# A graph-attention kernel on eight cores: early codes on ScalarE, entity sums first, and a plan with its own steps for each block (8-10-14-20-12)

## The chip, the cores and the metric

The kernel runs on all 8 cores of one Trainium2 chip. Each core computes 1,024 of the 8,192 rows, with no exchange between cores. The metric is the device time in microseconds (us) of the slowest core. Each core has TensorE (PE in the profile, with its weight loads as PEld), VectorE (DVE), ScalarE (ACT), GpSimd (POOL) and SyncE (SP), which here only issues transfers.

## What is computed

One graph-attention layer over x (8192 x 64), an adjacency matrix adj (8192 x 8192, int32, 0 or 1, sparse) and 8192 entity embeddings (64 wide):

```python
h = jnp.maximum(_layernorm(x, axis=-1), 0.0)
Wh = h @ W;  We = entity_embs @ W
scores = (Wh @ a1)[:, None] + (We @ a2)[None, :]
e = jnp.where(scores > 0, scores, 0.2 * scores)
e = jnp.where(adj > 0, e, -9e15)
attention = softmax(e, axis=1)
x = x + elu(attention @ entity_embs + h)
```

## The kernel before, in words

A core's adjacency slab comes in 64 tiles of 128 entities x 1024 rows, 512 KB each. Tile c needs, in this order: its transfer into one of 8 slots (`adj_slots`, queue SP; tile c is issued only when tile c-8 has been coded, L249), a **code** (`codes`, bf16, made from the int32 tile by ScalarE at L329 or by VectorE at L508, in one of 28 slots), a **count** on TensorE (L738 and L743, which add up what is needed to find a softmax shift for each row), a **mask** (the block's shift is added to the code, on GpSimd at L294 or on VectorE at L553), an **exponent** (VectorE, L566), an exponential (**weights**, ScalarE, L359, in one of 8 slots) and two matrix products: features (L772, each step) and denominators (L785, every second step for two tiles). "Step s" below is the work on tile s after its code: mask, exponent, weights, features. VectorE may run at most 8 steps ahead of L785, since the exponent waits for a free weights slot.

The 64 tiles are grouped in blocks (`BLOCKS`). All tiles of a block must be counted before its first mask: then comes a chain `found` (ScalarE, L335 and L340), `levels` (TensorE, L752), four small VectorE steps (L522 to L535, `shift_chain`), `spread` (TensorE, L758), `shift_rows` (ScalarE, L346), and the first mask. `compare_shifts` (VectorE, L543) gives the difference of two blocks' shifts, and `ratio` (ScalarE, L354) its exponential, for which ScalarE waits in place right after `shift_rows`. After a block, its sums are copied (L365, L580), turned (L794, L799), merged on VectorE (L597 to L606), and the running sums scaled on GpSimd (L300).

Every engine runs its program strictly in the order written. That order is set by tables: `CODE_STEP[c]` is the step in which code c is made (-1: before step 0), `CODES_BY` says by which engine (A is ScalarE, D is VectorE), `MASKS_ON` who makes the mask (P is GpSimd), `COUNT_STEP` when it is counted, and constants such as `FIND_AT` and `ROWS_AT` say how many steps ahead of a block's first step a part of the chain stands.

Before step 0 there is a setup: layer norm, the entity scores `s2` (VectorE and GpSimd, L413 to L418 and L279), the row `u_rows` (TensorE, L709), the extremes (L457 to L469, L716, L719), the ladder of bins (`climb`, L473), and the sum over all entities (`sum_entities`, L699, eight groups of two matmul passes each), which `average` (L572) uses.

Of the kernel before, what the change touches and what calls it, by code (L numbers as in the profile page):

```python
# [15 lines left out]
NJ = M // P  # L16
# [6 lines left out]
PARTS = 4  # L23
JP = NJ // PARTS

BLOCKS = [8, 10, 14, 16, 16]
ADJ_SLOTS, CODE_SLOTS, W_SLOTS = 8, 28, 8

HP = JP // 2
POOL_PRODS = [2 * JP, 2 * JP + HP, 3 * JP + HP]  # L30
ENT_SUMS = [4, 6]

FIND_AT, LEVELS_AT, CHAIN_AT, SPREAD_AT, ROWS_AT = 7, 7, 4, 5, 3
CHAIN = 3
# [10 lines left out]
NB = len(BLOCKS)  # L47
# [3 lines left out]

CODE_STEP = [-1, -1, -1, -1, -1, -1, -1, -1, -1, -1, -1, 0, 0, 0, 0, 0, 0, 0, 2, 2, 5, 6, 6, 6, 7, 9, 9, 9, 9, 9,
             9, 10, 10, 14, 14, 14, 15, 15, 16, 16, 18, 19, 19, 19, 19, 20, 24, 24, 25, 26, 26, 27, 27, 29, 29,
             31, 31, 32, 34, 35, 36, 36, 37, 39]
# [28 lines left out]
def build_program():  # L85
# [7 lines left out]
    with ExitStack() as es:  # L93
# [163 lines left out]
        @block.gpsimd  # L257
        def _(pool):

            pool.memset(ident[:, :], 0.0).then_inc(pool_step, 1)  # L260
            pool.memset(ones[:, :], 1.0).then_inc(ones_ready, 1)
            pool.memset(parity[:, :], 1.0).then_inc(pool_step, 1)
            pool.wait_ge(pool_step, 1)
            pool.affine_select(out=ident[:, :], in_=ident[:, :], compare_op=ALU.not_equal, fill=1.0,
                               base=0, pattern=[[-1, P]], channel_multiplier=1).then_inc(ident_ready, 1)
            pool.memset(ones_bf[:, :], 1.0).then_inc(ones_ready, 1)
            pool.memset(zeros_bf[:, :], 0.0).then_inc(ones_ready, 1)
            pool.wait_ge(pool_step, 2)
# [12 lines left out]

            pool.wait_ge(rstd_ready, 1)
            pool.tensor_tensor(base[:, :, :], xc[:, :, :], wide(rstd[:, :]), ALU.mult).then_inc(pool_step, 1)
            pool.tensor_scalar(x_less[:, :, :], xs[:, :, :], -1.0, None, ALU.add).then_inc(x_less_ready, 1)
            pool.wait_ge(pool_step, 3)
            pool.tensor_scalar(base[:, :, :], base[:, :, :], 0.0, None, ALU.max).then_inc(pool_step, 1)

            for s in range(NJ):
                b = BLOCK_OF[s]
                if MASK_ON_POOL[s]:  # L290
                    pool.wait_ge(shift_row_ready, b + 1)
                    wait_coded(pool, s)
# [3 lines left out]
                if b > 0 and s == min(FIRST[b] + SCALE_AT, FIRST[b + 1] - 1):  # L296

                    pool.wait_ge(merged, b)
                    pool.wait_ge(ratio_ready, b)
                    pool.tensor_tensor(sums[:, :, :], sums[:, :, :], wide(ratio[:, b % 2, :]), ALU.mult  # L300
                                       ).then_inc(scaled, 1)
                if s == NJ - 4:


                    pool.wait_ge(bare_ready, 1)
                    pool.wait_ge(ent_mean_ready, 1)
                    pool.tensor_tensor(bare_part[:, :, :],
                                       ent_mean[:, :].rearrange("p (o f) -> p o f", o=1).to_broadcast([P, NT, F]),
                                       wide(bare[:, :]), ALU.mult).then_inc(pool_step, 1)
                    pool.wait_ge(pool_step, 5)  # L310
                    pool.tensor_tensor(base[:, :, :], base[:, :, :], bare_part[:, :, :], ALU.add).then_inc(base_ready, 1)

        @block.scalar
        def _(act):
# [52 lines left out]
            for c in codes_at(-1):  # L367
                if CODE_ON_ACT[c]:
                    make_code(c)
                if c == FIRST[1] - 1:  # L370
                    find_levels(0)
                if c == CHAIN_AFTER:
                    copy_shifts(0)
            for s in range(NJ):
                b = BLOCK_OF[s]
                ahead = FIRST[b + 1] - s if b + 1 < NB else NJ
                make_weights(s)
                if ahead == FIND_AT:
                    find_levels(b + 1)
                if ahead == ROWS_AT:  # L380
                    copy_shifts(b + 1)
# [13 lines left out]
        def _(dve):  # L395
# [223 lines left out]
            mask(0)  # L619
            for s in range(NJ):  # L620
                b = BLOCK_OF[s]
                ahead = FIRST[b + 1] - s if b + 1 < NB else NJ
                if s + 1 < NJ and ahead != 1:
                    mask(s + 1)
                if ahead == CHAIN_AT - 1:
                    shift_chain(b + 1, 1)
                make_exponent(s)
                if ahead == CHAIN_AT:
                    shift_chain(b + 1, 0)
                if ahead == CHAIN_AT - 1:  # L630
                    shift_chain(b + 1, 2)
# [7 lines left out]
                if s == FIRST[b] + 2 and b + 2 < NB:
                    climb(b + 2)  # L640
                if b > 0 and s == FIRST[b] + COPY_AT:
                    copy_dens(b - 1)
                if b > 0 and s == FIRST[b] + MERGE_AT:
                    merge(b - 1)
# [41 lines left out]
        def _(pe):  # L686
# [123 lines left out]
                    count(c)  # L810
            for s in range(NJ):
                b = BLOCK_OF[s]
                ahead = FIRST[b + 1] - s if b + 1 < NB else NJ
                if s == NJ - 1:
                    sum_weights(s)
                sum_features(s)
                if ahead == LEVELS_AT:
                    levels(b + 1)
                if ahead == SPREAD_AT:
                    spread_shifts(b + 1)  # L820
# [25 lines left out]
```

## Time and profile before

| | us |
|---|---|
| median of 3 runs (lowest, highest) | 178.64 (177.57, 179.27) |
| the profiled execution | 177.92 |
| its span on the slowest core (core 6) | 176.4 |
| spans of the eight cores | 171.4 to 176.4 |
| TensorE busy | 140.2 (79%) |
| VectorE busy | 146.0 (83%) |
| ScalarE busy | 124.3 (70%) |
| GpSimd busy | 94.9 (54%) |
| main DMA queue, share of 16 engines | 64.3% |

The profiled execution takes 177.92 us, 1.5 more than the span from first to last instruction of its slowest core. All times below count from that span's start. An engine's row carries in brackets how long it was idle before, and on what.

### The profile page before, as it was taken

How to read it: one execution, taken by the hardware profiler on the slowest of the kernel's cores; microseconds unless marked ns; L12 is line 12 of the kernel's file. 1: busy time of each engine (PE TensorE's matmuls, PEld its weight loads, DVE VectorE, ACT ScalarE, POOL GpSimd, SP SyncE). 2: the span in 40 equal slices, each digit the busy share in tenths (PEclk: the TensorE clock that was granted, in tenths of full speed). 3: DMA queues.
4: the chain of work that ended last, by engine and by line, in shares of the span. 5: the costliest groups of instructions: out<-in, count | busy, mean ns of one | idle time of the engine just before them, and what ended most of it. 6: DMA issues, size and time to landing. Idle time of an engine off the chain costs nothing.

```text
span 176.4 us, 3117 instructions; the slowest of 8 cores (171.4 to 176.4 us)
## 1 busy us (share of the span) xinstructions
PE 140.2 (79%) x864; PEld 45.9 (26%) x864; DVE 146.0 (83%) x198; ACT 124.3 (70%) x136; POOL 94.9 (54%) x81
## 2 busy tenths in 40 slices
PE   0493974138499689799699988999999999999950
PEld 0333532113113133321324122333222223222120
DVE  0699667379938899797999999989999999999254
ACT  3133312637888299996999989999499979688411
POOL 3049600093000899422998830699796499796000
PEclk9999699955557999999999999999999999999998
DMA  6899993899999999999999997992000000000001
GB/s 126 211 293 312 361 289 138 293 260 302 337 321 348 338 324 319 322 348 292 298 298 311 349 342 265 311 374 99 0 0 4 2 0 0 0 4 2 0 2 59
DMA packets 10321, 36.39 MB, mean 206 GB/s; under 512 B 1216, under 2 KB 1472, under 8 KB 10304
## 3 DMA queue, kind: packets, MB, share of 16 engines
q1 hardware_dynamic: 10224, 36.18, 64.3%
q8 instruction: 7, 0.11, 0.3%
q14 instruction: 10, 0.08, 0.2%
q10 hardware_dynamic: 80, 0.02, 0.0%
HBM read 35.93 MB, written 0.26 MB: 205 GB/s over the span
## 4 chain that ended last, share of the span: by engine, by line
PE 51%; DMA 24%; issue 10%; DVE 7%; ACT 5%; DVEq 1%; SPq 0%; ACTq 0%
PE acc L772 26%; DMA adj_slots<-adj 20%; PE dens L785 13%; PE spread L743 5%; DMA ent_sb<-ent 4%; ACT weights L359 2%; ACT codes L329 2%; PE acc L699 2%; PE u_rows L709 1%; DVE codes L508 1%; PE acc L799 1%; PE dens L794 1%; DVE shift_diff L543 1%; PE spread L758 1%; DVE ladder L473 1%
## 5 line engine op out<-in xcount | busy, mean ns | idle before, releaser
L294 POOL TENSOR_TENSOR codes<-codes,shift_rows 128x512 int32<-128x512 int32 x56 | 77.8, 1424 | 50.8 <-ACT shift_rows L346 50.8
L566 DVE SCALAR_TENSOR_TENSOR weights<-u_rows,v_cols,codes 128x1024 f32<-128x1024 f32 x64 | 79.1, 1273 | 0.3 <-DVE codes L553 0.2
L359 ACT ACTIVATE weights<-weights,bias_cols 128x1024 f32<-128x1024 f32 x64 | 71.2, 1141 | 10.4 <-DVE weights L566 10.0
L772 PE MATMUL acc<-weights,ent_sb 128*64 128x512 f32 x256 | 67.8, 629 | 8.3 <-ACT weights L359 8.1
L329 ACT ACTIVATE codes<-adj_slots 128x1024 bf16<-128x1024 int32 x40 | 40.8, 1046 | 11.6 <-DMA adj_slots<-adj 11.6
L785 PE MATMUL dens<-weights,ones 128*32 128x512 f32 x256 | 35.0, 619 | 0.0
L772 PEld LDWEIGHTS acc<-weights,ent_sb 128*64 128x64 f32 x256 | 16.1, 140 | 45.9 <-issue 44.7
L508 DVE TENSOR_SCALAR codes<-adj_slots 128x1024 bf16<-128x1024 int32 x24 | 21.8, 927 | 3.5 <-DMA adj_slots<-adj 3.5
L743 PE MATMUL spread<-codes,ladder 128*64 128x512 bf16 x128 | 21.3, 420 | 2.3 <-DVE codes L508 2.2
L699 PE MATMUL acc<-ent_sb,ones 128*128 128x512 f32 x16 | 10.2, 782 | 2.1 <-DMA ent_sb<-ent 2.1
L738 PE MATMUL spread<-ones_bf,ladder 128*64 128x1 bf16 x80 | 7.8, 179 | 4.5 <-ACT codes L329 2.5
L743 PEld LDWEIGHTS spread<-codes,ladder 128*64 128x64 bf16 x128 | 7.7, 117 | 10.6 <-issue 8.4
L785 PEld LDWEIGHTS dens<-weights,ones 128*32 128x32 f32 x256 | 5.1, 108 | 20.0 <-issue 19.5
L279 POOL TENSOR_TENSOR weights<-ent_sb,wa 128x512 f32<-128x512 f32 x3 | 5.0, 1682 | 8.8 <-DMA ent_sb<-ent 8.8
L738 PEld LDWEIGHTS spread<-ones_bf,ladder 128*64 128x64 bf16 x80 | 5.2, 113 | 14.4 <-issue 14.0
L553 DVE TENSOR_TENSOR codes<-codes,shift_rows 128x1024 int16<-128x1024 int16 x8 | 6.6, 830 | 1.6 <-ACT shift_rows L346 1.6
L300 POOL TENSOR_TENSOR sums<-sums,ratio 128x512 f32<-128x512 f32 x4 | 4.2, 1044 | 5.9 <-DVE sums L606 3.3
L580 DVE COPY dens_sb<-dens 128x512 f32<-128x512 f32 x5 | 3.4, 686 | 4.5 <-PE dens L785 4.4
L346 ACT ACTIVATE shift_rows<-spread 128x1024 bf16<-128x1024 f32 x5 | 5.1, 1016 | 2.0 <-PE spread L758 2.0
L473 DVE TENSOR_TENSOR ladder<-s,edges 128x1024 bf16<-128x1024 f32 (+3 forms) x5 | 6.1, 1226 | 0.0
L365 ACT ACTIVATE acc_sb<-acc 128x512 f32<-128x512 f32 x5 | 2.9, 581 | 4.1 <-PE acc L772 4.1
L699 PEld LDWEIGHTS acc<-ent_sb,ones 128*128 128x128 f32 x16 | 3.9, 266 | 6.1 <-issue 6.0
(100 smaller groups left out, 82.9 us busy)
## 6 DMA issues: line engine op xcount, KB each, us to landing
adj_slots<-adj SPq DMA_DIRECT2D x64, 512.0 KB, 10.3
ent_sb<-ent SPq DMA_DIRECT2D x4, 512.0 KB, 7.9
xs<-x SPq DMA_DIRECT2D x1, 256.0 KB, 3.3
out<-result SPq DMA_DIRECT2D x2, 128.0 KB, 1.8
params_sb<-params ACTq DMA_DIRECT2D x1, 16.5 KB, 3.5
```

The lines of the kernel that those rows point to most:

```text
L294: pool.tensor_tensor(slot, slot, shift_rows[:, b % 2, :].bitcast(I32), ALU.add).then_inc(masked_pool, 1)
L329: nc.scalar.activation(codes[:, c % CODE_SLOTS, :], adj[:, c % ADJ_SLOTS, :], ACT.Sign, bias=-1.0, scale=2.0).then_inc(coded_act, 1)
L359: nc.scalar.activation(w, w, ACT.Exp, bias=bias_cols[:, s:s + 1]).then_inc(weights_ready, 1)
L473: dve.tensor_tensor(ladder[:, FIRST[b]:FIRST[b + 1], :], s2[:, FIRST[b]:FIRST[b + 1]].rearrange("p (c o) -> p c o", o=1).to_broadcast([P, ...
L508: dve.tensor_scalar(codes[:, c % CODE_SLOTS, :], adj[:, c % ADJ_SLOTS, :], 1.0, 0.0, ALU.min, ALU.max).then_inc(coded_dve, 1)
L553: dve.tensor_tensor(slot, slot, shift_rows[:, b % 2, :].bitcast(I16), ALU.add).then_inc(masked_dve, 1)
L566: dve.scalar_tensor_tensor(out=weights[:, s % W_SLOTS, :], in0=u_rows[:, :], scalar=v_cols[:, s:s + 1], in1=codes[:, s % CODE_SLOTS, :], o ...
L699: return pe.matmul(ent_sum_ps, ones[:, :], ent[:, g * per:(g + 1) * per, :].rearrange("p c f -> p (c f)"), start=(g == 0), stop=(g == NJ / ...
L738: last = pe.matmul(totals_ps[h * BINS:(h + 1) * BINS, :], ladder[:, c, :], column, start=(c == signed[0]), stop=(c == signed[-1]))
L743: last = pe.matmul(counts[h * BINS:(h + 1) * BINS, :], ladder[:, c, :], codes[:, c % CODE_SLOTS, h * BANK:(h + 1) * BANK], start=first, st ...
L772: last = pe.matmul(acc[b % 2][h * F:(h + 1) * F, :], ent[:, s, :], weights[:, s % W_SLOTS, h * BANK:(h + 1) * BANK], start=(s == FIRST[b]) ...
L785: last = pe.matmul(dens[b % 2][32 * g:32 * (g + 1), :], ones[:, 0:32], weights[:, (s - 1 + k) % W_SLOTS, h * BANK:(h + 1) * BANK], start=( ...
```

## The change

- `BLOCKS` goes from 8-10-14-16-16 to 8-10-14-20-12.
- The first 8 codes are all made by ScalarE (before: five of them), and the assignment of the others changes: 42 codes on ScalarE and 22 on VectorE, where 40 and 24 were. Masks: 6 on VectorE, 58 on GpSimd, where 8 and 56 were; all 32 of the last two blocks are on GpSimd.
- `ENT_SUMS` is [6, 6]: six groups of entity sums stand ahead of `u_rows`, none between it and the extremes.
- Each constant of the chain and of the block's end is now a list with a number for each block, and `CODE_STEP` is new.

```diff
-BLOCKS = [8, 10, 14, 16, 16]
+BLOCKS = [8, 10, 14, 20, 12]
-ENT_SUMS = [4, 6]
+ENT_SUMS = [6, 6]
-FIND_AT, LEVELS_AT, CHAIN_AT, SPREAD_AT, ROWS_AT = 7, 7, 4, 5, 3
+FIND_AT = [0, 5, 7, 5, 9]
+LEVELS_AT = [0, 5, 7, 5, 9]
+CHAIN_AT = [0, 4, 5, 4, 5]
+CHAIN_END_AT = [max(at - 1, 0) for at in CHAIN_AT]
+COMPARE_AT = [max(at - 2, 1) for at in CHAIN_AT]
+SPREAD_AT = [0, 4, 5, 4, 5]
+ROWS_AT = [0, 3, 3, 3, 3]
-COPY_AT, TURN_AT, MERGE_AT, SCALE_AT = 2, 2, 5, 9
-CHAIN_AFTER = 8
+COPY_AT = [1, 2, 6, 3, 0]
+TURN_AT = [1, 2, 7, 4, 0]
+MERGE_AT = [3, 8, 17, 8, 0]
+SCALE_AT = [0, 57, 59, 46, 12]
+CLIMB_AT = [0, 0, 3, 4, 9]
+CHAIN_AFTER, ROWS_AFTER = 9, 8
-CODES_BY = ("AADAADDA" "ADAAADAAAA" "AADDDDADADAAAA" "AADADDDAADAAAAAA" "ADDDADDADAAAADDA")
-MASKS_ON = ("DDPPDPPD" "PPPPPPPPPP" "PPPPPPPPPPPPDP" "PPPPPPPPPPPPPPPP" "DPPPPPPPPDPPPPDP")
+CODES_BY = ("AAAAAAAA" "AADAADADAA" "AADDADAADADAAA" "AADDDDAAAADADADDDAAA" "DADDAAAAADDA")
+MASKS_ON = ("DPPDDDPP" "PPPPPPPPPP" "DPPPPPPPPPDPPP" "PPPPPPPPPPPPPPPPPPPP" "PPPPPPPPPPPP")
+def ahead_of(s, at):
+    return [k for k in range(1, NB) if FIRST[k] - at[k] == s]
+def behind(s, at):
+    return [k for k in range(NB - 1) if FIRST[k + 1] + at[k] == s]
```

In `CODE_STEP`, codes 13 to 17 move from step 0 to step 2, code 38 from step 16 to 15, codes 42 and 43 from 19 to 24, codes 44 to 51 from steps 19 to 27 all to step 26.

**TensorE, the setup.** This is the start of TensorE's program before: four groups of entity sums, `u_rows`, two groups, the extremes (`dens<-ident,extremes`), their spread, the last two groups.

```order
L699 MATMUL acc<-ent_sb,ones 128x512 x4
L709 MATMUL u_rows<-ident,s1x 128x128 x8
L699 MATMUL acc<-ent_sb,ones 128x512 x2
L716 MATMUL dens<-ident,extremes 1x128 x3
L719 MATMUL dens<-tops,ones 128x3
L699 MATMUL acc<-ent_sb,ones 128x512 x2
```

And this is the same place in the changed kernel:

```order
L721 MATMUL acc<-ent_sb,ones 128x512 x6
L731 MATMUL u_rows<-ident,s1x 128x128 x8
L738 MATMUL dens<-ident,extremes 1x128 x3
L741 MATMUL dens<-tops,ones 128x3
L721 MATMUL acc<-ent_sb,ones 128x512 x2
```

Two groups moved from behind `u_rows` to ahead of it, so that nothing stands between `u_rows` and the extremes.

**ScalarE, from the first code to step 3.** Before: five early codes, the first block's `found`, one code, `shift_rows`, one code, weights 0, then six codes ahead of weights 1.

```order
L329 ACTIVATE codes<-adj_slots 128x1024 x5
L335 ACTIVATE totals_sb<-spread 128x1
L340 ACTIVATE found<-spread,totals_sb 128x512
L329 ACTIVATE codes<-adj_slots 128x1024
L346 ACTIVATE shift_rows<-spread 128x1024
L329 ACTIVATE codes<-adj_slots 128x1024
L359 ACTIVATE weights<-weights,bias_cols 128x1024
L329 ACTIVATE codes<-adj_slots 128x1024 x6
L359 ACTIVATE weights<-weights,bias_cols 128x1024
```

In the changed kernel:

```order
L351 ACTIVATE codes<-adj_slots 128x1024 x8
L357 ACTIVATE totals_sb<-spread 128x1
L362 ACTIVATE found<-spread,totals_sb 128x512
L351 ACTIVATE codes<-adj_slots 128x1024
L368 ACTIVATE shift_rows<-spread 128x1024
L351 ACTIVATE codes<-adj_slots 128x1024
L381 ACTIVATE weights<-weights,bias_cols 128x1024
L351 ACTIVATE codes<-adj_slots 128x1024 x2
L381 ACTIVATE weights<-weights,bias_cols 128x1024 x2
L351 ACTIVATE codes<-adj_slots 128x1024 x3
L381 ACTIVATE weights<-weights,bias_cols 128x1024
```

Eight codes now stand ahead of `found`, and of the six behind weights 0 only two are left there; three stand behind weights 2.

**VectorE, steps 14 to 19.** `weights<-u_rows,v_cols,codes` is an exponent. Before, from the exponent of step 15 on: codes 36 and 37, exponent 16, code 38, then `shift_diff`.

```order
L566 SCALAR_TENSOR_TENSOR weights<-u_rows,v_cols,codes 128x1024
L535 TENSOR_TENSOR shift<-shift_pos,shift_neg 128x8
L508 TENSOR_SCALAR codes<-adj_slots 128x1024 x2
L566 SCALAR_TENSOR_TENSOR weights<-u_rows,v_cols,codes 128x1024
L508 TENSOR_SCALAR codes<-adj_slots 128x1024
L543 TENSOR_TENSOR shift_diff<-shift 128x8
L566 SCALAR_TENSOR_TENSOR weights<-u_rows,v_cols,codes 128x1024 x3
```

In the changed kernel, from the exponent of step 14 on: exponent 15, codes 34 to 37, `shift_diff`, exponents 16 and 17.

```order
L586 SCALAR_TENSOR_TENSOR weights<-u_rows,v_cols,codes 128x1024
L555 TENSOR_TENSOR shift<-shift_pos,shift_neg 128x8
L586 SCALAR_TENSOR_TENSOR weights<-u_rows,v_cols,codes 128x1024
L528 TENSOR_SCALAR codes<-adj_slots 128x1024 x4
L563 TENSOR_TENSOR shift_diff<-shift 128x8
L586 SCALAR_TENSOR_TENSOR weights<-u_rows,v_cols,codes 128x1024 x2
```

`shift_diff` moved from behind code 38 to behind code 37, and code 38 left VectorE for ScalarE.

## Rows read from the trace of the kernel before

**Rows 1.** The page's head: the span

```profile
span 176.4 us, 3117 instructions; the slowest of 8 cores (171.4 to 176.4 us)
```

**Rows 2.** Windows (stretch, length, busy us per engine, granted clock, DMA share, GB/s)

```profile
26.00:31.00 5.00, 2.46 (x26) 1.42 (x26) 3.88 (x10) 1.29 (x3) 0.00 (x0) 1.00 0.35 139
...
40.00:53.00 13.00, 10.00 (x48) 2.91 (x50) 9.72 (x12) 10.83 (x14) 1.15 (x1) 0.50 0.99 318
...
119.00:169.00 50.00, 49.92 (x309) 12.96 (x306) 44.98 (x52) 38.58 (x39) 35.85 (x28) 1.00 0.03 10
```

**Rows 3.** Waits of the transfer queue's engine (waiting for VectorE's codes): total, times, longest

```profile
SPq L231 <- DVE codes L508: 17.5, 9, 10.4
```

**Rows 4.** Timelines of VectorE and ScalarE in the setup (start, duration, [idle before])

```profile
28.09 1.89 DVE L508 TENSOR_SCALAR codes<-adj_slots 128x1024 bf16<-128x1024 int32 x3
20.12 0.21 DVE L463 TENSOR_REDUCE extremes<-s 128x1 f32<-128x64 f32 x1
26.84 1.06 ACT L329 ACTIVATE codes<-adj_slots 128x1024 bf16<-128x1024 int32 x1 [3.95 <-DMA adj_slots<-adj]
```

**Rows 5.** Chain of work that ended last: start us, us, what

```profile
30.94 0.70 ACT found L340
33.87 12.72 DMA adj_slots<-adj
50.89 0.21 PE spread L752 x4
52.99 0.16 DVE shift L535
70.09 11.81 DMA adj_slots<-adj
84.16 1.13 ACT weights L359
85.42 1.05 PE acc L772 x4
86.47 1.89 PE spread L743 x16
108.74 0.61 PE spread L758 x8
```

**Rows 6.** Timeline of VectorE around step 16 (start, duration, [idle before])

```profile
82.07 0.69 DVE L508 TENSOR_SCALAR codes<-adj_slots 128x1024 bf16<-128x1024 int32 x1 [1.12 <-DMA adj_slots<-adj]
82.68 1.26 DVE L543 TENSOR_TENSOR shift_diff<-shift 128x8 f32<-128x8 bf16 x1
```

**Rows 7.** Timeline of TensorE: setup and the first feature product

```profile
16.28 2.55 PE L709 MATMUL u_rows<-ident,s1x 128*128 128x128 f32 x16 [3.30 <-DVE s1x L448]
21.63 0.81 PE L716 MATMUL dens<-ident,extremes 128*1 128x128 f32 x6
40.16 1.98 PE L772 MATMUL acc<-weights,ent_sb 128*64 128x512 f32 x4 [3.09 <-ACT weights L359]
```

**Rows 8.** Timeline of TensorE: steps 26 and 32, and two late steps

```profile
106.52 2.12 PE L772 MATMUL acc<-weights,ent_sb 128*64 128x512 f32 x8 [0.75 <-ACT weights L359]
118.06 1.02 PE L772 MATMUL acc<-weights,ent_sb 128*64 128x512 f32 x4
162.79 1.94 PE L772 MATMUL acc<-weights,ent_sb 128*64 128x512 f32 x8
165.66 1.08 PE L772 MATMUL acc<-weights,ent_sb 128*64 128x512 f32 x4
```

**Rows 9.** The page's costliest groups: count, busy us, mean ns, idle before

```profile
L294 POOL TENSOR_TENSOR codes<-codes,shift_rows 128x512 int32<-128x512 int32 x56 | 77.8, 1424 | 50.8 <-ACT shift_rows L346 50.8
L566 DVE SCALAR_TENSOR_TENSOR weights<-u_rows,v_cols,codes 128x1024 f32<-128x1024 f32 x64 | 79.1, 1273 | 0.3 <-DVE codes L553 0.2
L346 ACT ACTIVATE shift_rows<-spread 128x1024 bf16<-128x1024 f32 x5 | 5.1, 1016 | 2.0 <-PE spread L758 2.0
```

**Rows 10.** Transfers of the adjacency tiles, from issue to landing

```profile
DMA to landing us min/median/max: 4.8/10.3/18.7
```

More of the change, by code:

```diff
@@ L49 @@
 assert FIRST[-1] == NJ and all(n % 2 == 0 for n in BLOCKS)
-CODE_STEP = [-1, -1, -1, -1, -1, -1, -1, -1, -1, -1, -1, 0, 0, 0, 0, 0, 0, 0, 2, 2, 5, 6, 6, 6, 7, 9, 9, 9, 9, 9,
-             9, 10, 10, 14, 14, 14, 15, 15, 16, 16, 18, 19, 19, 19, 19, 20, 24, 24, 25, 26, 26, 27, 27, 29, 29,
-             31, 31, 32, 34, 35, 36, 36, 37, 39]
-CODES_BY = ("AADAADDA" "ADAAADAAAA" "AADDDDADADAAAA" "AADADDDAADAAAAAA" "ADDDADDADAAAADDA")
-MASKS_ON = ("DDPPDPPD" "PPPPPPPPPP" "PPPPPPPPPPPPDP" "PPPPPPPPPPPPPPPP" "DPPPPPPPPDPPPPDP")
+CODE_STEP = [-1, -1, -1, -1, -1, -1, -1, -1, -1, -1, -1, 0, 0, 2, 2, 2, 2, 2, 3, 4, 6, 6, 7, 7, 7, 9, 9, 10, 10,
+             10, 10, 10, 12, 13, 15, 15, 15, 15, 15, 16, 17, 20, 24, 24, 26, 26, 26, 26, 26, 26, 26, 26, 27, 28,
+             30, 31, 31, 33, 36, 39, 39, 41, 41, 41]
+CODES_BY = ("AAAAAAAA" "AADAADADAA" "AADDADAADADAAA" "AADDDDAAAADADADDDAAA" "DADDAAAAADDA")
+MASKS_ON = ("DPPDDDPP" "PPPPPPPPPP" "DPPPPPPPPPDPPP" "PPPPPPPPPPPPPPPPPPPP" "PPPPPPPPPPPP")
 CODE_ON_ACT = [by == "A" for by in CODES_BY]
@@ L63 @@
 assert all(0 <= s and c - s < CODE_SLOTS for c, s in enumerate(CODE_STEP) if s >= 0)
-COUNT_STEP = [max(CODE_STEP[c], FIRST[BLOCK_OF[c] - 1] - ROWS_AT + 1 if BLOCK_OF[c] > 1 else -1) for c in range(NJ)]
+COUNT_STEP = [max(CODE_STEP[c], FIRST[b - 1] - ROWS_AT[b - 1] + 1 if b > 1 else -1) for c, b in enumerate(BLOCK_OF)]
+def ahead_of(s, at):
+    return [k for k in range(1, NB) if FIRST[k] - at[k] == s]
+def behind(s, at):
+    return [k for k in range(NB - 1) if FIRST[k + 1] + at[k] == s]
 def codes_at(step):
@@ L295, in _ @@
                                        ).then_inc(masked_pool, 1)
-                if b > 0 and s == min(FIRST[b] + SCALE_AT, FIRST[b + 1] - 1):
+                if b > 0 and s == min(FIRST[b] + SCALE_AT[b], FIRST[b + 1] - 1):
                     pool.wait_ge(merged, b)
@@ L371, in _ @@
                     find_levels(0)
-                if c == CHAIN_AFTER:
+                if c == ROWS_AFTER:
                     copy_shifts(0)
             for s in range(NJ):
-                b = BLOCK_OF[s]
-                ahead = FIRST[b + 1] - s if b + 1 < NB else NJ
                 make_weights(s)
[L378 to L381, printed above, removed]
+                for k in ahead_of(s, FIND_AT):
+                    find_levels(k)
+                for k in ahead_of(s, ROWS_AT):
+                    copy_shifts(k)
                 for c in codes_at(s):
@@ L384, in _ @@
                         make_code(c)
-                if b > 0 and s == FIRST[b] + COPY_AT:
-                    copy_features(b - 1)
+                for k in behind(s, COPY_AT):
+                    copy_features(k)
             copy_features(NB - 1)
@@ L591, in scale_den @@
                 dve.wait_ge(ratio_ready, b)
+                dve.wait_ge(merged, b)
                 return done(dve.tensor_tensor(den[:, :], den[:, :], ratio[:, b % 2, :], ALU.mult))
@@ L621, in _ @@
                 b = BLOCK_OF[s]
-                ahead = FIRST[b + 1] - s if b + 1 < NB else NJ
-                if s + 1 < NJ and ahead != 1:
+                ends = s + 1 == FIRST[b + 1]
+                if not ends:
                     mask(s + 1)
-                if ahead == CHAIN_AT - 1:
-                    shift_chain(b + 1, 1)
+                for k in ahead_of(s, CHAIN_END_AT):
+                    shift_chain(k, 1)
                 make_exponent(s)
[L628 to L631, printed above, removed]
+                for k in ahead_of(s, CHAIN_AT):
+                    shift_chain(k, 0)
+                for k in ahead_of(s, CHAIN_END_AT):
+                    shift_chain(k, 2)
                 for c in codes_at(s):
@@ L634, in _ @@
                         make_code(c)
-                if ahead == max(CHAIN_AT - 2, 1):
-                    compare_shifts(b + 1)
-                if ahead == 1:
+                for k in ahead_of(s, COMPARE_AT):
+                    compare_shifts(k)
+                if ends and s + 1 < NJ:
                     mask(s + 1)
[L639 to L644, printed above, removed]
+                for k in range(2, NB):
+                    if s == FIRST[k - 2] + CLIMB_AT[k]:
+                        climb(k)
+                for k in behind(s, COPY_AT):
+                    copy_dens(k)
+                for k in behind(s, MERGE_AT):
+                    merge(k)
                 if s == FIRST[NB - 1]:
@@ L812, in _ @@
                 b = BLOCK_OF[s]
-                ahead = FIRST[b + 1] - s if b + 1 < NB else NJ
                 if s == NJ - 1:
@@ L816, in _ @@
                 sum_features(s)
[L817 to L820, printed above, removed]
+                for k in ahead_of(s, LEVELS_AT):
+                    levels(k)
+                for k in ahead_of(s, SPREAD_AT):
+                    spread_shifts(k)
                 if s % 2 == 1 and s < NJ - 1:
                     sum_weights(s)
-                if b > 0 and s == FIRST[b] + TURN_AT:
-                    turn(b - 1)
+                for k in behind(s, TURN_AT):
+                    turn(k)
                 for c in counts_at(s):
```

## Prediction, made before the changed kernel was run

> **What bounds the kernel now.** I read the windows first, because the mean shares of the page mix stages. From 119 to 169 us TensorE is busy 49.92 of 50 us at full clock [rows 2]: at the end the kernel is bound by TensorE, whose work is the same before and after (64 feature products, their denominators, 64 counts). So what the change is worth is how much earlier TensorE gets to its last unbroken run. Next the chain of waits, backwards from there: ahead of it stand transfers of adjacency tiles, one that landed at 33.87 + 12.72 = 46.59 us and one at 70.09 + 11.81 = 81.90 [rows 5]. Placed by the code order (VectorE's code at 82.07 [rows 6] is that of step 16, tile 38; the other is tile 17, the last of block 1), these are 21 tiles apart: (81.90 - 46.59) / 21 = 1.68 us a tile. The middle of the kernel is thus bound by arrival. Third, why arrival is late: from 26 to 31 us the DMA engines are only 0.35 busy [rows 2], and the queue's longest wait for a VectorE code is 10.4 us [rows 3]. Codes 2, 5 and 6 belong to VectorE, which is in the setup until 28.09 [rows 4]; they hold three of eight slots, so transfers 10 and on are not issued.
>
> The step on which all hangs is 16. Its weights start at 84.16 and its feature product at 85.42 [rows 5]. Tile 38 landed at 81.90; between them stand VectorE's code, `shift_diff` (1.26 us, [rows 6]) and ScalarE's `ratio`. From 85.42 on TensorE hardly waits: the largest idle time after it is 0.75 us, ahead of step 26 [rows 8].
>
> **The change, part by part. Term 1, early codes on ScalarE: -3.2 us.** ScalarE makes its early codes as tiles land (tile 7: starts at 26.84 with 3.95 us of idle before, [rows 4]), so three more cost 3 x 1.06 of an idle engine, nothing on the path. Slots are then free one code after each landing, and the stall goes: 5 x (1 - 0.35) = 3.25 us of DMA time. The chip's cores share memory, so bounds: at most 3.6 (all of it and the ragged restart), at least 1.5, if half comes back as slower tiles. I take 3.2, near the upper end, since the share is 0.99 in the next long window [rows 2], so idle time is lost and not shifted. All later tiles land 3.2 earlier: tile 38 at 78.7, and tile 51, the last of the larger block 3, at 78.7 + 13 x 1.68 = 100.5. The engines must keep freeing slots for that; see the rival on a thin queue.
>
> **Term 2, the order at steps 15 and 16: -1.1 us.** Code 38 is now ScalarE's, in step 15, and `shift_diff` stands behind code 37, 1.68 us before tile 38 lands. Its 1.26 us and `ratio` fit beside the last transfer. What is left after landing is one code (1.06) with about 0.1 of release and the weights: 78.7 + 1.15 = 79.85, and 79.85 + 1.26 = 81.1 for the feature product (1.26 from weights start to product start: 85.42 - 84.16). Terms 1 and 2 together: 81.1 - 85.4 = -4.3 at step 16. If the cover of `shift_diff` fails, 1.1 comes back.
>
> **Term 3, steps 16 to 32: -0.75 and +1.0.** Before, step 16 to step 32 is 118.06 - 85.42 = 32.64 us [rows 5, 8], of which 0.75 is the idle time ahead of step 26. The same 25 codes are counted in it after (only their place moves), and one turn, one `levels` and one `spread` lie in it in both. New is that block 3's counts end late. Sixteen passes, eight codes, cost 1.89, 0.24 a code [rows 5]. Five fewer codes are counted before step 26 (-1.2), so product 26 starts at 81.1 + 21.1 - 0.75 - 1.2 = 100.25 and ends near 101.2 (half of 1.94, [rows 8]), and eight counts follow to 103.1. Code 51 is there at 101.6: no wait. Then `found` 0.7 with about 0.2 of waits, to 104.0; levels to shift 53.15 - 50.89 = 2.3 [rows 5], to 106.3; `spread` 0.6; `shift_rows` 1.0; mask 1.42; exponent 1.27 [rows 9]; weights 1.13, release 0.14: product 32 can start at 111.9. TensorE's own work from 103.1 is five products (0.94), three pairs of denominators (2.87 - 1.88 = 1.0, [rows 8]), levels, spread and five counts: 9.7, to 112.8. The chain fits under it by 0.9, but queues are in order: I count 0.1 at `spread`, 0.5 ahead of product 29 and 0.4 ahead of product 30, whose weights stand behind `shift_rows`. That is +1.0, with bounds 0 and 2. Product 32 starts at 118.06 - 4.3 - 0.75 + 1.0 = 114.0.
>
> **What I cost at nothing.** Entity sums: the extremes are ready at 20.33 [rows 4], yet their matmuls start at 21.63 [rows 7]; two groups moved ahead of `u_rows` into its 3.30 us of idle give 1.3. Ahead of it all, the first block's chain also loses the VectorE codes (1.89). Together the first product comes perhaps 4 us before 40.16. But steps 11 to 16 wait for tiles 31 and 38, so this lies under arrivals; worth up to 1.3 if arrivals did not bind. The later step for block 1's codes (13 to 17 in step 2) lets weights 1 and 2 out earlier, under the same cover. Block 4 all on GpSimd: `shift_rows` 4 needs `spread` at step 47, which TensorE reaches 114.0 + 16 x 0.94 + 7 + 1.7 (7 counts) + 0.94 (a turn, like a product) = 138.9; + 0.6 + 1.0 = 140.5. Twelve masks and two more GpSimd operations, at 1.42 each, end at 160.4; weights 63 at 162.8. TensorE wants them for the last denominators at 168.7 - 4.05 - 1.94 = 162.7. Level: cost 0, bound 0.7. Longest wait for whoever stands behind: VectorE's exponents, then ScalarE.
>
> **The sum.** -4.3 - 0.75 + 1.0 = -4.05, the tail behind the last product being the same code. Against the profiled execution: 177.92 (span 176.4, [rows 1], and 1.5 around it) gives 173.9. The median of the runs, 178.64, is 0.7 higher: 174.6. I give 174.2, between the two.
>
> **The rivals.**
>
> *TensorE never waits again.* Arrivals gain 3.6 and term 3 adds nothing: -0.4 and -1.0, 172.8. For it: the chain fits by 0.9. Against: three in-order waits that I can name.
>
> *Arrivals do not move as I think*, so the change doesn't do what it is for. If all eight cores get the idle time back as a slower rate, term 1 is 0 to 1.5 and the gain 0.85 to 2.35: -1.6 on average, 176.7. For it: eight cores stall and resume at about the same time, on shared memory. Against: the stall is in the program order and takes 65% of 5 us, and the windows after it are full (0.99, [rows 2]).
>
> *TensorE's clock falls at the wait for tile 31.* From 40 to 53 us the granted clock is 0.50, the lower level of 1.2 GHz, after TensorE had mostly waited [rows 2, 7]. In the changed kernel code 31 stands ahead of weights 11 on ScalarE, and tile 31 lands at 78.7 - 7 x 1.68 = 66.9, while block 1's first steps are fed from the mid-fifties on: TensorE waits some 3 us ahead of step 11, in pieces between counts. If the low level then holds as long again (13 us and more), half speed takes twice the time for steps 11 to 16 and block 3's first counts (six steps of 1.43 and eight counts of 0.24, 10.5 us), less the 6 us in which they would wait for tile 38 anyway: about 4 late, gain gone, 178. Against: the pieces are under 2 us. The Trainium skill (TensorE: Matmul & The Clock Gate, HAM oscillation) has waits for DMA between bursts throw the array back to its half rate; the trace agrees at 40 us, where it cost nothing because arrivals bound. By that rule the time is the 178 of this rival.
>
> *The transfer queue runs thin (the slower side).* Tile 51 is issued only after code 43, now ScalarE's in step 24. From 79.85 ScalarE has nine weights (1.13), four codes (1.06 at most) and a copy: code 43 at about 94. Landing takes 4.8 at least, 10.3 in the median, 18.7 at most [rows 10]. At 4.8, 98.8, hidden under 100.5. At 10.3, 104.3: +3.8, 178.0. It becomes slower than now by over 1% from 94 + 12.2 on, where tile 51 lands 5.7 after my 100.5. Priced midway between median and maximum, 14.5: 108.5, +8.0, 182. Against: the long landings are those of a deep queue, and here it would be three tiles deep.
>
> **How the numbers follow.** Forecast (172.8 to 176) 0.55; no more waits (171 to 172.8) 0.10; arrivals unmoved (176 to 178) 0.13, half of it over 1%; clock 0.09; thin queue up to 178.5 0.05, beyond it 0.08. About 1% is what a measurement of this kernel can tell from no change; that is 1.8 us. Faster: 0.55 + 0.10 + 0.07 = 0.72. Slower: 0.08. Same: 0.20. The range leaves out the slow end: 171.3 to 178.5.
>
> **What would show it right or wrong.** Term 1: DMA share near 1 from 26 to 31 us, tile 17 coded near 43.5 and not 46.7, no queue wait near 10 us for VectorE. Term 2: weights 16 at about 80, `shift_diff` ending before code 38 starts. Term 3: the first product of step 32 near 114, few short waits between 100 and 114. Block 4: no wait of TensorE after 140. The forecast is wrong if TensorE waits over 1 us anywhere after step 18, if the granted clock is 0.5 after 60 us, or if the DMA share dips between 90 and 105.

## The result and the profile after

The changed kernel takes 184.78 us (median of 4 runs, 183.05 to 186.78) beside 178.38 for the kernel before: ratio 1.029, 95% interval 1.018 to 1.039, so it is slower. A ratio compares only executions outside a slower state that any version can fall into, in which some cores show a lower granted clock (here 184.16 and 183.05 us of the four), and so need not be the quotient of the medians. The forecast was 174.2, in a range of 171.3 to 178.5. The profiled execution takes 184.16 us; its slowest core is core 4. The page of after, head, slices and costliest groups:

```profile
span 182.6 us, 3129 instructions; the slowest of 8 cores (170.0 to 182.6 us)
...
PEclk9999659656999998899999999999995899999997
DMA  6899999999999999999937999940000000000001
...
L316 POOL TENSOR_TENSOR codes<-codes,shift_rows 128x512 int32<-128x512 int32 x58 | 75.1, 1333 | 47.5 <-ACT shift_rows L368 47.5
...
L586 DVE SCALAR_TENSOR_TENSOR weights<-u_rows,v_cols,codes 128x1024 f32<-128x1024 f32 x64 | 79.2, 1274 | 2.7 <-POOL codes L316 1.8
...
L528 DVE TENSOR_SCALAR codes<-adj_slots 128x1024 bf16<-128x1024 int32 x22 | 28.1, 1305 | 6.9 <-DMA adj_slots<-adj 6.9
```

VectorE's exponents cost what they did [rows 9], but its 22 codes take 28.1 us, 1305 ns each: something sits in them that is no work. The spans by core fall into two groups: 170.0 to 171.5 on cores 1, 2, 6 and 7, and 178.8 to 182.6 on cores 0, 3, 4 and 5. The same program does two things. The timeline of core 4 first, then that of core 1 (start, duration, [idle before]):

```profile
110.52 25.19 POOL L316 TENSOR_TENSOR codes<-codes,shift_rows 128x512 int32<-128x512 int32 x20 [8.54 <-ACT shift_rows L368]
110.97 1.39 DVE L528 TENSOR_SCALAR codes<-adj_slots 128x1024 bf16<-128x1024 int32 x1
...
125.44 11.42 DVE L528 TENSOR_SCALAR codes<-adj_slots 128x1024 bf16<-128x1024 int32 x2
...
136.41 1.24 PE L765 MATMUL spread<-codes,ladder 128*64 128x512 bf16 x4 [4.60 <-DVE codes L528]
136.79 7.23 DVE L586 SCALAR_TENSOR_TENSOR weights<-u_rows,v_cols,codes 128x1024 f32<-128x1024 f32 x6
138.15 2.34 ACT L381 ACTIVATE weights<-weights,bias_cols 128x1024 f32<-128x1024 f32 x2 [8.43 <-DVE weights L586]
```

```profile
106.97 26.17 POOL L316 TENSOR_TENSOR codes<-codes,shift_rows 128x512 int32<-128x512 int32 x20 [9.74 <-ACT shift_rows L368]
...
121.88 2.68 DVE L528 TENSOR_SCALAR codes<-adj_slots 128x1024 bf16<-128x1024 int32 x2
```

The rows with x2 are codes 61 and 62, in step 41. On core 1 the pair takes 2.68 us, on core 4 11.42, of which code 61 alone is 10.82. It ends at 125.44 + 10.82 = 136.26, 0.55 us after the end of GpSimd's unbroken run of masks, 110.52 + 25.19 = 135.71 (an undisturbed code takes 0.68); its tile had landed at 119.5. All four late cores show it (pairs of 11.40 to 11.42), none of the other four. On core 1 GpSimd's run is 1 us longer (26.17): there VectorE got in between two masks. The longest VectorE code of any core before was 1.8 us, and no run of masks was longer than 10; this one has 20.

Two entries of the tables made it so. Before, GpSimd scaled the running sums after the tenth mask of block 3 (`SCALE_AT` 9) and paused for that; here is the kernel before, core 6:

```profile
111.56 13.90 POOL L294 TENSOR_TENSOR codes<-codes,shift_rows 128x512 int32<-128x512 int32 x10 [8.77 <-ACT shift_rows L346]
126.56 1.04 POOL L300 TENSOR_TENSOR sums<-sums,ratio 128x512 f32<-128x512 f32 x1 [1.10 <-DVE sums L606]
```

Now it does so at the block's end (`SCALE_AT` 46). And codes 61 and 62 moved from steps 36 and 37 to step 41: before they were asked for with at most two masks left in the run, now code 61 with eight.

The run's length alone does not explain the wait. Code 55, of the same form, is asked for in the first mask of the same run, with 19 masks behind it (the 110.97 row), and gets in after that one mask: 1.39 us on core 4, at most that on the others. What the traces do separate is how long the run has already lasted. In the fourteen profiles of this case 597 VectorE codes in this form were asked for in one of the first ten masks of a run that went on behind it, and the longest took 1.84 us. Of 28 asked for in the eleventh mask of such a run one waited for the run's end (code 42, 2.52 us, with one mask left). Of 24 asked for in the twelfth, all of them code 61, 15 did. No run moved code 61 to an earlier mask of the run, so that this is the condition is not shown.

The same stretch in windows, core 4, then core 1 (columns as in [rows 2]):

```profile
119.00:140.00 21.00, 15.09 (x94) 4.56 (x92) 21.00 (x11) 12.52 (x14) 16.71 (x14) 0.91 0.09 34
```

```profile
119.00:140.00 21.00, 21.00 (x142) 6.05 (x136) 20.10 (x24) 19.17 (x22) 16.56 (x14) 1.00 0.00 1
```

VectorE counts as busy for all of the 21 us with 11 instructions, where core 1's did 24. The exponents stand behind the two codes, ScalarE's weights behind those (8.43 us idle), and TensorE is idle for 5.9 us of the window; behind it the page's clock row has the digits 5 and 8. The chain of core 4 has it as:

```profile
120.88 9.96 POOL codes L316 x8
130.96 5.23 issue
136.86 1.20 DVE weights L586
138.15 1.16 ACT weights L381
139.44 3.65 PE acc L794 x8
```

What the first term of the change was meant to do it did. From 26 to 31 us the DMA share of core 4 is 0.87, where it was 0.74 on the same core before, and 0.98 in the mean of the eight cores, where it was 0.71. The queue's longest wait for a VectorE code is 4.8 us ([rows 3] had 10.4). The window of core 4, its queue's waits, and block 4's masks on core 1:

```profile
26.00:31.00 5.00, 2.72 (x36) 1.34 (x35) 1.65 (x6) 2.38 (x4) 0.00 (x0) 0.91 0.87 302
```

```profile
SPq L253 <- DVE codes L528: 14.0, 12, 4.8
```

```profile
138.62 11.18 POOL L316 TENSOR_TENSOR codes<-codes,shift_rows 128x512 int32<-128x512 int32 x9 [0.45 <-ACT shift_rows L368]
...
152.18 3.74 POOL L316 TENSOR_TENSOR codes<-codes,shift_rows 128x512 int32<-128x512 int32 x3
...
157.90 1.08 PE L794 MATMUL acc<-weights,ent_sb 128*64 128x512 f32 x4 [0.17 <-ACT weights L381]
```

### The profile page after: what moved, and what is told of

Its sections match the earlier page's. It is cut to its first block, busy times and chain, and to the rows that moved or that the text cites. A ratio compares the mean times of both kernels' runs of the same rounds, so it can differ in the third digit from the quotient of the medians.

```text
span 182.6 us, 3129 instructions; the slowest of 8 cores (170.0 to 182.6 us)
## 1 busy us (share of the span) xinstructions
PE 143.4 (79%) x868; PEld 46.3 (25%) x868; DVE 147.9 (81%) x194; ACT 127.3 (70%) x138; POOL 92.2 (51%) x83
## 4 chain that ended last, share of the span: by engine, by line
DMA 36%; PE 22%; issue 16%; ACT 8%; DVE 8%; POOL 6%; SPq 2%; DVEq 1%; ACTq 0%; POOLq 0%
DMA adj_slots<-adj 36%; PE acc L794 14%; POOL codes L316 6%; PE dens L807 5%; ACT weights L381 4%; DVE weights L586 4%; ACT codes L351 3%; DVE codes L528 1%; PE spread L765 1%; SPq L268 1%; DVE codes L573 1%; SPq L272 1%; PE acc L821 1%; DVE ladder L493 1%; DVE den L613 0%
## 5 line engine op out<-in xcount | busy, mean ns | idle before, releaser
L316 POOL TENSOR_TENSOR codes<-codes,shift_rows 128x512 int32<-128x512 int32 x58 | 75.1, 1333 | 47.5 <-ACT shift_rows L368 47.5
L586 DVE SCALAR_TENSOR_TENSOR weights<-u_rows,v_cols,codes 128x1024 f32<-128x1024 f32 x64 | 79.2, 1274 | 2.7 <-POOL codes L316 1.8
L794 PE MATMUL acc<-weights,ent_sb 128*64 128x512 f32 x256 | 69.2, 639 | 12.0 <-ACT weights L381 11.9
L351 ACT ACTIVATE codes<-adj_slots 128x1024 bf16<-128x1024 int32 x42 | 43.4, 1047 | 8.9 <-DMA adj_slots<-adj 8.4
L528 DVE TENSOR_SCALAR codes<-adj_slots 128x1024 bf16<-128x1024 int32 x22 | 28.1, 1305 | 6.9 <-DMA adj_slots<-adj 6.9
L721 PE MATMUL acc<-ent_sb,ones 128*128 128x512 f32 x16 | 11.8, 905 | 1.9 <-DMA ent_sb<-ent 1.9
L493 DVE TENSOR_TENSOR ladder<-s,edges 128x512 bf16<-128x512 f32 (+4 forms) x5 | 5.3, 1053 | 0.0
L573 DVE TENSOR_TENSOR codes<-codes,shift_rows 128x1024 int16<-128x1024 int16 x6 | 5.2, 859 | 0.0
L712 PE MATMUL dens<-params_sb 64*128 64x64 f32 x4 | 1.1, 423 | 4.9 <-DMA params_sb<-params 4.9
```

The source lines that it names most:

```text
L351: nc.scalar.activation(codes[:, c % CODE_SLOTS, :], adj[:, c % ADJ_SLOTS, :], ACT.Sign, bias=-1.0, scale=2.0).then_inc(coded_act, 1)
L493: dve.tensor_tensor(ladder[:, FIRST[b]:FIRST[b + 1], :], s2[:, FIRST[b]:FIRST[b + 1]].rearrange("p (c o) -> p c o", o=1).to_broadcast([P, ...
L528: dve.tensor_scalar(codes[:, c % CODE_SLOTS, :], adj[:, c % ADJ_SLOTS, :], 1.0, 0.0, ALU.min, ALU.max).then_inc(coded_dve, 1)
L573: dve.tensor_tensor(slot, slot, shift_rows[:, b % 2, :].bitcast(I16), ALU.add).then_inc(masked_dve, 1)
L586: dve.scalar_tensor_tensor(out=weights[:, s % W_SLOTS, :], in0=u_rows[:, :], scalar=v_cols[:, s:s + 1], in1=codes[:, s % CODE_SLOTS, :], o ...
L721: return pe.matmul(ent_sum_ps, ones[:, :], ent[:, g * per:(g + 1) * per, :].rearrange("p c f -> p (c f)"), start=(g == 0), stop=(g == NJ / ...
```

## The experiments

Theory: **a VectorE code asked for in a long back-to-back run of GpSimd masks may not get in until the run ends**. Rivals: the codes wait for their tiles or for a slot (either would stand as idle time ahead of the code, and VectorE counts as busy); a fixed phase between the two engines decides; without it the gain would still be missing.

**Codes 61 and 62 to ScalarE.** The last two VectorE codes of the plan, 61 and 62; all else as in the changed kernel.

```diff
-... "DADDAAAAADDA")
+... "DADDAAAAAAAA")
```

> Codes 61 and 62, VectorE's only codes inside GpSimd's run of 20 back-to-back masks of block 3, go to ScalarE; nothing else changes. Theory (VectorE's code waits for GpSimd's whole run, 10.8 us in four of eight cores): no VectorE code above 2 us, all eight spans at 169 to 173, time 171.5 to 174.5, faster than before by 2 to 4%. Rival (the late cores are late for another cause, thin transfers or the order of step 41): spans stay in two groups and the time stays above 180.

Measured: 177.81 us, ratio 0.996 (0.992 to 1.001). No VectorE code takes over 2 us, and the 7 us are back, so the theory stands. But the time is 3.3 us above the 174.5 that I allowed, and three cores of the profile have spans of 175.3 to 176.1, where I allowed 173.

**A pause ahead of mask 44, or of mask 48.** GpSimd waits there until VectorE has made code 62: code 61 asks during mask 43, and of the 8 masks behind it in the run none is left, or 4. The edit for mask 44 (the other has 48):

```diff
+                    if s == 44:
+                        pool.wait_ge(coded_dve, count_not(CODE_ON_ACT, 62))
```

> As the changed kernel, but GpSimd waits ahead of mask 44 until VectorE has made code 62. Theory (GpSimd's unbroken run starves VectorE): the code starts when mask 43 ends, no VectorE code above 2 us, all spans 169 to 173, time 172 to 175. Rival (the code instruction itself takes 10.8 us on some cores, whatever GpSimd does): two groups of spans, above 180; and then GpSimd's pause comes on top.

> The same pause ahead of mask 48, four masks later. Theory: a starved code 61 gets in when mask 47 ends, so its duration on the cores it hits is 10.8 - 4 x 1.24 = 5.9 us in place of 10.8; the cores it does not hit show 1.0 and 1.8. The late cores lose about 5 us less. Rival (a fixed delay of some 10 us): 10.8 stays.

Timeline of the first on core 1, then of the second on core 3:

```profile
107.39 15.35 POOL L318 TENSOR_TENSOR codes<-codes,shift_rows 128x512 int32<-128x512 int32 x12 [9.76 <-ACT shift_rows L370]
...
122.30 1.59 DVE L530 TENSOR_SCALAR codes<-adj_slots 128x1024 bf16<-128x1024 int32 x2
```

```profile
105.35 20.30 POOL L318 TENSOR_TENSOR codes<-codes,shift_rows 128x512 int32<-128x512 int32 x16 [7.40 <-ACT shift_rows L370]
...
120.27 6.54 DVE L530 TENSOR_SCALAR codes<-adj_slots 128x1024 bf16<-128x1024 int32 x2
```

At 44 the pair takes 1.6 us on all eight cores: 176.59 us (median of 4), ratio 0.982 (0.973 to 0.991), faster than before but above the 175 that I allowed. At 48 six cores wait until mask 47 is done, four more masks instead of eight (pair 6.5 us); on cores 2 and 7 VectorE got in (2.69 us): 177.20 us in a single run. Where code 61 is passed over, the wait is as long as what GpSimd has left of its run (5.91 to 5.94 us, where I expected 5.9). That is the decisive pair of runs: nothing about the codes' tiles or slots differs between the two.

**Another form of the same two codes.** One of their operands is now `u_rows` in PSUM, times zero.

```diff
+                if c in (61, 62):
+                    dve.scalar_tensor_tensor(out=codes[:, c % CODE_SLOTS, :], in0=u_rows[:, :], scalar=0.0,
+                                             in1=adj[:, c % ADJ_SLOTS, :], op0=ALU.mult, op1=ALU.add
+                                             ).then_inc(coded_dve, 1)
+                    return
```

> Codes 61 and 62 are made by VectorE as u_rows x 0 + adj, the exponent's form (one operand from PSUM, one from SBUF), with the same result; GpSimd is as in the changed kernel. Theory (only the fast form, which competes with GpSimd for its access to SBUF, can starve): both codes take 1.27 us each on all cores, spans 169 to 173, about 174 us. Rival (VectorE's slot in step 41 or the tile's arrival is what is late): long waits stay, above 180.

Timeline, core 4, GpSimd's run unbroken:

```profile
108.65 25.27 POOL L316 TENSOR_TENSOR codes<-codes,shift_rows 128x512 int32<-128x512 int32 x20 [9.15 <-ACT shift_rows L368]
...
123.56 2.35 DVE L529 SCALAR_TENSOR_TENSOR codes<-u_rows,adj_slots 128x1024 bf16<-128x1024 f32 x2
```

2.34 to 2.35 us for the pair on all eight cores, no wait, 175.56 us in a single run. The exponents have the same form and keep their 1274 ns beside the masks. The Trainium skill (SBUF — State Buffer, "SBUF: two separate sides") has GpSimd and some VectorE operations take a shared port pair as an exclusive lock, held for one instruction, the other engine being blocked meanwhile. These runs agree with the lock, as the form with one operand in PSUM never waits; but the wait was for the instruction that ran and eight more. The new form is also the slower one (1.21 us beside 0.68), so what frees it, the operand in PSUM or the slower way of working, isn't told apart. The form stands in four more kernels below, and on their 32 cores no code 61 or 62 waited either.

**Another phase.** Two 128x1 operations on VectorE ahead of code 61, so that it asks 0.30 to 0.34 us before a mask ends and not 0.43 to 0.45.

> The changed kernel with two tiny VectorE operations (128 x 1) ahead of code 61, so that it asks some 0.15 us later within mask 43; results are unchanged. Phase theory (a code starves only when it asks about 0.44 us before the end of a GpSimd mask, as all eight first codes did): no starvation, all spans 169 to 176, about 176 us. Chance theory (any code behind such a run can starve, at any phase): again some cores with 10.8 us in one code and spans near 180.

187.45 us in a single run; five of eight cores starve (10.67 to 10.72 us), three don't. At one and the same phase both happen. What picks between them stays open. And where code 61 got in, code 62, asked for a mask later with seven behind it, always got in after one mask (1.77 us).

**Term 1 alone**: the kernel before with only the first eight codes on ScalarE.

```diff
-CODES_BY = ("AADAADDA" ...
+CODES_BY = ("AAAAAAAA" ...
```

> The kernel before with one part of the change: all eight codes of block 0 on ScalarE. My first term (the transfers' stall from 26 to 31 us is lost time for good): DMA share near 1 in 26 to 31, tile 38 lands near 77 in place of 76.5 to 81.9, all spans 2.5 to 3.5 shorter, time 175 to 176, ratio 0.982 to 0.986. Rival (eight cores share the memory, the time comes back as slower tiles): tile 38 within 1 us of before, ratio 0.995 to 1.0.

175.89 us, ratio 0.985 (0.975 to 0.996). Tile 38 lands at 76.4 to 78.1 on the eight cores, where it was 76.5 to 81.9. The time is as expected, the spans are not: the longest is 2.1 us shorter (174.3), the shortest as before (171.4). Windows of the kernel before, core 7 and core 2, show why the gain is unequal (core 6 is in [rows 2], share 0.35):

```profile
26.00:31.00 5.00, 2.94 (x22) 1.39 (x20) 1.51 (x6) 2.86 (x4) 0.00 (x0) 0.71 0.88 311
```

```profile
26.00:31.00 5.00, 2.93 (x18) 1.47 (x18) 3.00 (x6) 1.23 (x2) 0.00 (x0) 0.66 0.44 175
```

**Term 2 on top of it**: code 38 also to ScalarE, in step 15 (the edit in words).

```diff
-CODE_STEP: code 38 in 16
+CODE_STEP: code 38 in 15
-CODES_BY: code 38 by D
+CODES_BY: code 38 by A
```

> The kernel before with the first eight codes on ScalarE, and with code 38 moved from VectorE in step 16 to ScalarE in step 15, so that shift_diff stands behind code 37: terms 1 and 2 of the prediction without the new plan. Term 2 as predicted: product 16 comes 1.1 us earlier than with term 1 alone (where it lay at 79.3 to 81.6 with tile 38 at 76.4 to 78.1, 2.4 to 3.7 behind the landing), so about 2.4 behind tile 38's landing; the end 1.1 earlier, 174.8, ratio 0.979. Rival: product 16 is earlier but the gain is lost by product 32, which then waits for tile 47 and the chain of block 3 (in this plan block 3 ends with tile 47): 175.9, ratio 0.985.

176.35 us, ratio 0.993 (0.988 to 0.998): nothing on top of term 1. Product 16 starts 3.5 us behind tile 38's landing in the mean of the cores, 3.2 with term 1 alone; in the changed kernel it is 2.5. Missed. ScalarE starts code 38 1.25 us behind the landing in the mean (up to 2.2), as `shift_rows` and `ratio` still stand ahead of it; in the changed kernel it starts 0.14 behind on all eight cores. So moving the code helps only where ScalarE is through with these two when the tile lands.

**Entity sums alone**, in the kernel before.

```diff
-ENT_SUMS = [4, 6]
+ENT_SUMS = [6, 6]
```

> The kernel before with only the entity sums moved: six groups ahead of u_rows, none between it and the extremes. Prediction: the extremes and the ladder come 1.3 us earlier, the first product up to 1.3 earlier, and nothing of it reaches the end, since arrivals bind from step 11 on: within 0.3 us of the kernel before, ratio 0.997 to 1.003. Rival: the earlier setup also frees VectorE for codes 2, 5 and 6 earlier, whose lateness stalls the transfers, so up to 1.3 us of term 1 comes with it: 177.1, ratio 0.993.

177.69 us, ratio 1.003 (0.998 to 1.009): nothing, as predicted.

**The 3 us that the first experiment still lacked.** Two rivals: code 52 on VectorE, waiting for its tile ahead of block 3's chain, and a transfer queue that runs thin. To the kernel with the other form of codes 61 and 62 I did first the one, then also the other, which frees slots earlier (both edits in words).

```diff
-CODE_STEP: code 52 in 27
+CODE_STEP: code 52 in 29
```

```diff
-CODE_STEP: codes 42 to 47 in 24, 24, 26, 26, 26, 26
+CODE_STEP: codes 42 to 47 in 21, 22, 24, 24, 25, 25
```

> The one-port form of codes 61 and 62, and code 52 moved from step 27 to step 29, behind the chain of block 3. Theory (VectorE waits for tile 52 ahead of block 3's chain on the cores whose queue runs thin, product 32 then at 114 to 118 in place of 112): product 32 at 111 to 113.5 on all cores, slowest span near 172, time 173 to 174.5. Rival (it is tile 51 that binds): spans as with the one-port form alone, 170 to 174, 175.5.

> As the kernel with code 52 in step 29, and codes 42 to 47 moved from steps 24 and 26 to 21, 22, 24, 24, 25, 25, so that slots come free earlier. Theory (the queue runs thin from 85 to 100 us): DMA share there back from 0.77 to 0.97 to above 0.97, tiles 51 and 52 land 1 to 2 us earlier, time 172 to 174. Rival (arrival no longer binds once code 52 is out of the way, TensorE does): within 0.3% of that kernel.

Windows of core 4, first and second kernel:

```profile
76.00:90.00 14.00, 9.95 (x62) 3.31 (x60) 10.17 (x10) 10.01 (x12) 13.61 (x11) 0.76 0.98 322
90.00:104.00 14.00, 14.00 (x92) 3.99 (x90) 13.90 (x19) 11.48 (x12) 3.39 (x3) 1.00 0.67 194
```

```profile
76.00:90.00 14.00, 12.31 (x92) 4.39 (x90) 13.09 (x12) 11.57 (x13) 14.00 (x11) 1.00 1.01 329
90.00:104.00 14.00, 13.70 (x98) 3.75 (x94) 12.64 (x20) 13.20 (x15) 2.90 (x3) 1.00 0.98 305
```

The first: 178.10 us, ratio 1.001 (0.995 to 1.006), missed; code 52 was not it. Tile 51 lands at 102.6 on core 4, and the DMA share is 0.67. The second: 176.00, ratio 0.985 (0.978 to 0.992), tile 51 at 96.9 to 99.2 everywhere. Earlier slots help, but the time is 2 us above the 172 to 174 that I expected. The rows show one thing more: the clock, 0.76 from 76 to 90 on the bad core. So these two cores differ in more than the slots. On the cores whose clock is 1.00 in that window the share from 90 to 104 is 0.83 to 0.90 in the first kernel and 0.92 to 1.00 in the second, so the slots do their part without the clock. The clock is in the timelines as well; here the kernel with codes 61 and 62 on ScalarE, product 16 on core 2 and on core 1:

```profile
80.07 1.08 PE L794 MATMUL acc<-weights,ent_sb 128*64 128x512 f32 x4 [1.43 <-ACT weights L381]
```

```profile
81.27 1.80 PE L794 MATMUL acc<-weights,ent_sb 128*64 128x512 f32 x4 [3.38 <-ACT weights L381]
```

After the longer wait for tile 38 TensorE runs at its lower level of 1.2 GHz (granted clock 0.5). In the ten profiles of kernels with the new plan 19 of 80 cores show a clock below 1 from 76 to 90 us, after waits of 1.9 to 4.1 us. A wait of that length doesn't always do it: six of the other 61 waited 1.9 to 3.3 us and kept the full clock. On the 19, product 18 comes 6.4 to 7.9 us after product 16, on the 61 4.9 to 5.0; tile 51 is issued at 95.5 in the mean and not at 92.5, lands at 100.7 and not 97.8, and product 32 starts at 116.1 and not 113.6.

**TensorE kept busy ahead of product 16**, by 8 or 16 matmuls that add zeros, on top of the last kernel.

```diff
+                if s == 16:
+                    for k in range(8):
+                        pe.matmul(acc[1][(k % 2) * F:(k % 2 + 1) * F, :], zeros_bf[:, 0:1].to_broadcast([P, F]),
+                                  ones_bf[:, 0:1].to_broadcast([P, BANK]), start=False, stop=False)
```

> The version with steadier transfers (one-port form for codes 61 and 62, code 52 in step 29, codes 42 to 47 spread) plus eight matmuls on TensorE ahead of feature product 16 that add zeros (constant operands, 128x512 bf16). They run in the time in which TensorE waits for tile 38. Theory (clock): in the runs so far, every core whose idle time ahead of product 16 was long (2.0 to 4.1 us) and whose granted clock from 76 to 90 us was under 1 had product 18 6.4 to 7.9 us after product 16 instead of 5.0, issued tile 51 at 94 us or later, and ended last. With the idle time broken up no core should show a clock under 1.00 from 76 to 90, products 16 and 18 should lie 5.0 us apart on all eight, product 32 at 111.5 to 114.5 everywhere, spans 170 to 173, median 174.5 to 175.5, ratio 0.975 to 0.985. Rival (the late cores are late because their tiles land late, the clock is a by-product): 176.0 as without the fill, product 32 still at 116 on one or two cores. Second rival: the fill delays product 16 where the wait was short, and costs 0.5 to 1 us on every core.

> The same with sixteen such matmuls. If the clock is what matters and eight leave a gap that is still too long on a core with a late tile 38, sixteen remove that too, and the cores whose tile 38 is early pay about 1.5 us at product 16, of which little is left at the end, since product 32 is held by transfers: 174.5 to 176. If the fill is only added work: about 1 to 2 us slower than with eight.

175.90 us (ratio 0.993, 0.987 to 0.999) and 175.94 (0.993, 0.988 to 0.998). With 8 one core still falls to half clock (core 4, product 18 at 6.7 behind 16), with 16 none; but no time is gained: the kernel without the fill had 176.00 and 0.985 (0.978 to 0.992), and the intervals overlap. With 8 I had expected 0.975 to 0.985, missed; with 16, 174.5 to 176. One core in eight fell without the fill too, so the runs can't price it, and the slowest cores that are left (174.0 with 16) are those with a late tile 38 (78.9 at the latest).

## Why the prediction was wrong

**The step that failed: what I costed at nothing.** I costed the moved masks in block 4 only. The change makes GpSimd's run in block 3 one of 20 masks and leaves two VectorE codes behind its twelfth; they stand nowhere in my sum. Leaving them out was to take them for codes like the one of 0.69 us in [rows 6], hidden beside other work, with no reason given. On half of the cores they took 11.4 us, and the median went to 184.78 us and not to 174.2. The time is that of the slowest of eight, so a wait that meets about every second core meets nearly each execution. My slower rival, the thin transfer queue, is not what happened in the changed kernel's profile: tile 51 lands at 97.2 to 101.1. The signs that I had named for a wrong forecast do appear there (a DMA share of 0.73 from 90 to 104 us on core 4, waits of TensorE over 1 us between step 18 and 119 us on seven cores, a granted clock of 0.5 after 60 us on seven), but none of them sits where the 11 us are lost.

**On the four cores without it the times are near the walk's, in part by luck.** Product 16 starts at 78.4 to 79.9 (I had 81.1), 32 at 111.8 to 113.3 (114.0); spans are 170.0 to 171.5, where the sum wanted 172.4. But the sum started from the slowest core. In the mean of the eight cores product 16 moved from 81.7 to 79.5 and product 32 from 115.4 to 113.1: 2.1 and 2.3 us, where I had 4.3 and 4.05. Masks of block 4 done at 155.92, TensorE waiting 0.17 us for them: "level, cost 0" was right (a mask took 1.24 us there, not 1.42; and 138.9 in that walk should read 138.7).

**Term 1 was right in kind, too large in size.** The idle share of 0.65 is that of core 6 alone. The eight cores of before have shares of 0.74, 0.91, 0.44, 0.78, 0.74, 0.86, 0.35 and 0.88 from 26 to 31 us, 0.71 in the mean: 1.4 us of idle time and not 3.25. Tile 38 moved by 1.4 in the mean of the cores (78.5 to 77.1), by 3.8 on the worst. I took all terms from the slowest core of one execution, and its lateness, chance in part, was counted as something that the change removes.

**Term 2**: 2.5 us from tile 38 to product 16, near what I had (78.7 to 81.1), but beside 3.2 in the mean of the cores before, not 3.5, and only together with the new plan. **Term 3**: product 16 to 32 takes 33.5 us in the mean, before 33.7; I had 32.9 for after.

**So even without the wait the gain is not 4.05 us.** Seven versions that have eight early codes on ScalarE and not the wait (among them the kernel before with nothing but these eight codes) take 175.6 to 176.6 us; six of them have ratios, of 0.982 to 0.993, which is 1.2 to 3.2 us, and their intervals overlap. Two more gain nothing: codes 61 and 62 on ScalarE (0.996) and code 52 in step 29 (1.001). Term 1 alone has 0.985, so it can be all of the gain, and what the new plan adds can't be told from zero. That the thin queue takes the gain away is shown for the second of the two, which the earlier slots bring to 0.985; for the first it is argued from its tile 51, at up to 102.8.

**The clock rival** named the mechanism and the wrong place. In the changed kernel's profile seven of eight cores have a clock of 0.76 to 0.88 between 62 and 76 us, around the wait for tile 31. Step 11 to 12 then takes 3.5 to 4.0 us and not 2.2, and nothing follows, as tile 38 binds. The fall that costs comes one wait later, at tile 38, in other profiles of the plan, and there it sets off what I had as a rival by itself: later issue of tile 51, thin queue. The Trainium skill (TensorE: Matmul & The Clock Gate, "HAM oscillation") has waits for DMA between bursts throw the array back to half rate; the 19 cores above agree. They start product 32 2.5 us later, of which their later tile 38 makes 0.4.

## What to carry to other kernels

When work moves from VectorE to GpSimd, look at how long GpSimd's unbroken runs become and at what VectorE operations on SBUF operands fall into them: one of them may wait for the whole rest of the run. Here it was the first code asked for more than ten masks into a run, on about half of the cores, and with eight cores that is enough. Look at the minimum and maximum of the group on all cores, since a starved instruction counts as busy. Break the run with a wait on the other engine, or give the VectorE operation a form with an operand in PSUM. And size a term on all cores: the profile's slowest core is in part only unlucky, and a term read from it alone comes out too large, here about twice.

## What the hardware showed unexpectedly

An engine that asks for its turn in the middle of another's instruction may be passed over eight times more (10.8 us), and whether it is differs from core to core at the same phase: 4, 6 and 5 of 8 cores in three profiles. Codes asked for in the first ten masks of a run never took over 1.84 us. And one wait of 2 to 4 us on TensorE can cost 1.4 to 2.9 us more in the following two steps through the clock (19 of 80 cores).
